# Four changes of order in a fused early-fusion transformer block: weight copies, layernorm steps, row matmuls, a bias add

## What was changed

Four things are moved; no operation but the bias add changes its size. ScalarE's four weight copies (`w_hi`) go behind the third batch's token copies, and one by one between the feed-forward weights' copies. In the second layernorm the rest of the first Newton step goes from period (4, 4) to (4, 3), and the two further steps from (5, 0) and (5, 1) to (4, 4) and (5, 0); the row that ends it stays at (5, 1). In the slots whose last period has no V or O use of the small bank, `max_row` comes after the second score step and its `top_tile`. The last batch's bias add, one operation on 128x1280 in slot 2, becomes five on 128x256 in slots 2 to 4, with the store in slot 5 and the load of the first batch's `h` behind `spread(5)`.

```diff
--- before.py
+++ after.py
@@ -365,7 +365,7 @@
             for S in range(SLOTS - 1):
                 b, s = divmod(S, PAIRS)
                 spread(S)
-                if S == 4:
+                if S == 5:
                     sp.wait_ge(late_stored, 16)
                     load_h(0)
                 if s == 5 and b:
@@ -443,12 +443,20 @@
             delta_low(0)
             for b in range(4, LATE):
                 store_tokens(b)
+            def late_tokens(n):
+                pool.wait_ge(xn_ready, TT * B)
+                hb = h_all[:, LATE * TT + n, :]
+                pool.tensor_tensor(hb, hb, bo_row[:, :], ALU.add).then_inc(bo_added, 1)
+
             pool.wait_ge(h_stored, 16 * LATE)
             for S in range(SLOTS):
-                if S == 2:
-                    store_tokens(LATE)
+                if S == 5:
+                    pool.wait_ge(bo_added, LATE + TT)
+                    pool.dma_start(h_dram[LATE].rearrange("j p d -> p j d"), h_all[:, LATE * TT:LATE * TT + TT, :]).then_inc(late_stored, 16)
                 for u in range(10):
                     half, j = divmod(u, TT)
+                    if (S, u) in ((2, 3), (2, 8), (3, 3), (3, 8), (4, 3)):
+                        late_tokens(2 * S + half - 4)
                     if j == 0:
                         if S + 1 < SLOTS:
                             (delta_low if half else delta)(S + 1)
@@ -679,11 +687,14 @@
                         project(p // 2, S + 2, p % 2)
                     if small_use(S, p):
                         small_fill(small_use(S, p))
-                    if p == 4 and S + 1 < SLOTS:
+                    early = small_use(S, p) and small_use(S, p)[0] in "VO"
+                    if p == 4 and S + 1 < SLOTS and early:
                         max_row(S + 1)
                     scores(N + 1)
                     if top_use(S, p, 1):
                         top_tile(*top_use(S, p, 1))
+                    if p == 4 and S + 1 < SLOTS and not early:
+                        max_row(S + 1)
                     for u in ATTENDS[p]:
                         if 10 * S + u >= 0:
                             attend(10 * S + u)
@@ -882,12 +893,14 @@
             for b in range(2):
                 for i in range(4):
                     copy_h(b, i)
-            act.wait_ge(wmul_ready, 1)
-            for i in range(4):
+            def weight_high(i):
                 dst = w_hi[i][:, :, :].rearrange("p k n -> p (k n)") if i < 3 else wo_hi[:, :, :].rearrange("p k n -> p (k n)")
                 fn(dst, w_raw[i][:, :], ACT.Copy, scale=wmul[:, i:i + 1]).then_inc(w_hi_ready, 1)
+
             for i in range(4):
                 copy_h(2, i)
+            act.wait_ge(wmul_ready, 1)
+            weight_high(0)
             for n in range(6):
                 copy_h(3 + n // 4, n % 4)
                 w, g = divmod(n, 2)
@@ -901,6 +914,8 @@
                         dst = ffn_hi[w][:, :].rearrange("p (f n) -> p f n", n=D)[:, 3 * g:3 * g + 3, m * 128:(m + 1) * 128]
                         src = ps[:, bank + m, 0:384].rearrange("p (f n) -> p f n", n=128)
                     fn(dst, src, ACT.Copy, scale=wmul[:, 4 + w:5 + w]).then_inc(ffn_hi_ready, 1)
+                if 1 <= n < 4:
+                    weight_high(n)
                 if n == 4:
                     normalise1(0)
 
@@ -1366,9 +1381,9 @@
                     first_guess(link2[b])
                 if (s, p) == (4, 2):
                     first_step_half(link2[b])
-                if (s, p) == (4, 4):
+                if (s, p) == (4, 3):
                     first_step_rest(link2[b])
-                if (s, p) in ((5, 0), (5, 1)):
+                if (s, p) in ((4, 4), (5, 0)):
                     next_step(link2[b])
                 if (s, p) == (5, 1):
                     rows2(b)
```

## What the kernel has to compute

```python
h = einsum('bhid,oi,od->bho', x, weighted_sum, weight)      # 8 x 512 x 256
h = concatenate([h, txt], axis=1)                           # 8 x 640 x 256
# attention: 16 heads of 64, softmax over 640 keys
n = layernorm(h)
Q, K, V = n @ W_Q + b_Q, n @ W_K + b_K, n @ W_V + b_V
h = h + softmax(Q K^T / 8) V @ W_O + b_O
# feed-forward: 768 wide; act_qdq rounds to 16 bits by the tensor's largest value,
# lpbq_dequant rounds weights to 4 bits in blocks of 32
n = act_qdq(layernorm(h))
up, gate = act_qdq(n @ dq(W_up).T), act_qdq(n @ dq(W_gate).T)
h = h + act_qdq(act_qdq(gate * qdq_u16(sigmoid(gate))) * up) @ dq(W_down).T
```

## Where the time went without the edit

| | before |
|---|---|
| median of 3 runs | 1961.93 us (1960.1 to 1963.29) |
| profiled execution, own time | 1961.76 us |
| span of the profile | 1960.0 us |
| TensorE (PE) busy | 1760.5 us (90%) |
| VectorE (DVE) busy | 1296.0 us (66%) |
| ScalarE (ACT) busy | 1148.6 us (59%) |
| GpSimd (POOL) busy | 1089.4 us (56%) |
| exponential, ACT L913, 640 of them | 794 ns mean |
| row matmul, PE L574, 320 of them | 219 ns median |
| score maximum, DVE L1297, 640 of them | 822 ns mean |
| Newton step's parts, DVE rs<-rs on 128x5 | 160 to 170 ns, at times over 1 us |

### One profiled run, no edit

One profiled execution on the slowest core, in us unless ns is written; L12 is line 12 of the kernel. 1 busy time (PEld: TensorE's weight loads), 2 busy tenths in 40 slices (PEclk: granted clock), 3 DMA queues, 4 the chain that ended last, 5 costly groups with the idle time before them and its releaser, 6 DMA issues.

```text
span 1960.0 us, 38838 instructions
## 1 busy us (share of the span) xinstructions
PE 1760.5 (90%) x14819; PEld 1021.2 (52%) x14819; DVE 1296.0 (66%) x2015; ACT 1148.6 (59%) x1806; POOL 1089.4 (56%) x766
## 2 busy tenths in 40 slices
PE   8798899999999999999999999999999879894079
PEld 7685444554555455455545544554555346662068
DVE  3986555567556665765665675557656549798976
ACT  0454566566666666666666566656656636697700
POOL 2034677666767666676767676666767710174100
PEclk9899999999999999999999999999999989997589
DMA  8340001000100100010001001000100100145624
GB/s 324 103 158 28 28 15 32 19 15 15 42 22 15 42 15 15 15 48 15 15 15 49 15 16 42 22 15 15 42 15 22 42 21 0 47 181 203 222 76 128
DMA packets 73076, 106.52 MB, mean 54 GB/s; under 512 B 26032, under 2 KB 47792, under 8 KB 72912
## 3 DMA queue, kind: packets, MB, share of 16 engines
q1 hardware_dynamic: 63280, 86.08, 13.5%
q10 hardware_dynamic: 7136, 9.44, 1.3%
q0 software_dynamic: 2496, 8.80, 1.3%
HBM read 72.17 MB, written 31.78 MB: 53 GB/s over the span
## 4 chain that ended last, share of the span: by engine, by line
PE 67%; DVE 14%; ACT 10%; issue 5%; DMA 2%; POOL 1%; ACTq 0%; DVEq 0%; SPq 0%; POOLq 0%
PE ps L608 16%; PE ps L622 14%; PE ps L564 10%; PE ps L642 5%; ACT probs L913 5%; PE ps L651 5%; PE ps L826 4%; PE ps L852 4%; PE ps L585 4%; DVE G L1579 2%; DVE umax L1582 2%; DMA wo_raw<-wo_t 2%; PE ps L633 2%; PE ps L520 1%; DVE nmax L1297 1%
## 5 line engine op out<-in xcount | busy, mean ns | idle before, releaser
L913 ACT ACTIVATE probs<-ps,sc 128x640 f32<-128x640 f32 x640 | 508.4, 794 | 490.9 <-PE ps L608 485.8
L1297 DVE TENSOR_REDUCE nmax<-ps 128x2 f32<-128x640 f32 x640 | 525.9, 822 | 360.9 <-PE ps L585 354.8
L466 POOL TENSOR_TENSOR psum_p<-psum_p,probs 128x640 f32<-128x640 f32 x384 | 615.3, 1602 | 238.6 <-ACT probs L913 223.1
L622 PE MATMUL ps<-probs,v_part 128*64 128x320 f32 x2560 | 418.6, 448 | 0.0
L466 POOL TENSOR_TENSOR psum_p<-probs 128x640 f32<-128x640 f32 x128 | 197.4, 1543 | 201.7 <-ACT probs L913 201.6
L622 PEld LDWEIGHTS ps<-probs,v_part 128*64 128x64 f32 x2560 | 156.0, 136 | 163.9 <-issue 81.6
L585 PE MATMUL ps<-KH,QH 64*128 64x320 f16 x1280 | 194.2, 300 | 27.2 <-DVE nmax L1297 26.5
L608 PE MATMUL ps<-QH,KL 64*128 64x320 f16 x1280 | 192.4, 297 | 0.0
L608 PE MATMUL ps<-QH,dk_hi 64*128 64x320 f16 x1024 | 159.4, 308 | 18.5 <-ACT probs L913 14.3
L608 PEld LDWEIGHTS ps<-QH,dk_hi 64*128 64x128 f16 x1024 | 49.2, 93 | 221.2 <-ACT probs L913 126.1
L608 PE MATMUL ps<-QL,dk_hi 64*128 64x320 f16 x1024 | 154.1, 298 | 0.0
(11 more groups left out here) (237 smaller groups left out, 3345.7 us busy)
## 6 DMA issues: line engine op xcount, KB each, us to landing
inv_all<-inv_scratch SPq DMA_DIRECT2D x126, 160.0 KB, 3.1
xbuf<-x_t SPq DMA_DIRECT2D x32, 512.0 KB, 3.6
u_scratch<-ubuf SPq DMA_DIRECT2D x48, 320.0 KB, 2.2
uin<-u_scratch SPq DMA_DIRECT2D x30, 512.0 KB, 4.1
h_scratch<-h_all POOLq DMA_DIRECT2D x8, 640.0 KB, 3.9
h<-h_scratch SPq DMA_DIRECT2D x8, 640.0 KB, 4.4
h_scratch<-h SPq DMA_DIRECT2D x8, 640.0 KB, 4.3
hin<-h_scratch SPq DMA_DIRECT2D x10, 512.0 KB, 5.1
```

What stands on the lines that cost most here:

```text
L466: pool.tensor_tensor(dst, src, probs[:, N % RING, :, :], ALU.add).then_inc(sum_done, 1)
L622: last = mm(av[64 * h:64 * h + 64, :], v_part[S // 2 % 2][:, j, c:c + 64], probs[:, N % RING, h, :], start=j == 0, stop=j == TT - 1)
L913: fn(probs[:, N % RING, :, :], score, ACT.Exp, scale=S_SCORE).then_inc(prob_ready, 1)
L1297: v.tensor_reduce(nmax[:, S % 2, 2 * t:2 * t + 2, half], peak, op=ALU.max, axis=AX.X, negate=True).then_inc(top_free, 1)
```

## A guess before measuring

In the attention slots TensorE, busy 90% of the span, was taken to set the end. Sum: 1961.9 - 12 (layernorm steps) - 4 (row matmuls) - 4 (bias) = 1942 us, range 1936 to 1952.

## Timing with the edit

Run time went down by 1.0%.

| | before | after |
|---|---|---|
| median | 1962.11 us (4 runs) | 1941.7 us (1941.32 to 1943.8, 4 runs) |
| ratio to before | | 0.9899, 95% interval 0.9882 to 0.9916 |
| span of the profile | 1960.0 us | 1939.9 us |
| TensorE busy | 1760.5 us | 1755.0 us |
| mean granted clock of TensorE | 0.963 | 0.967 |

The account below looks back on a forecast made before the run.

Parts of the forecast that it names:

- Layernorm steps: Period (5, 1): Newton step and row delay the next maximum, TensorE idles 2.17 us; over seven batches, net -12 us.
- 3 us given back: Periods the steps move to: VectorE has some slack, but tiny operations can stretch over 1 us beside GpSimd; 3 us lost.
- Row matmuls: 18 slots with the new order: second score step still waits for its exponential, so only 0.2 us each, -4 us.
- Bias tile by tile: Before the next slot's key differences on GpSimd: 2.89 us add delays ScalarE, VectorE, then TensorE; about -4 us, once.
- Weight halves: Start: TensorE's 7.5 us wait for token copies goes, but VectorE works to about 90 us and TensorE waits anyway; 0 us.
- The way to a slower kernel: Steps in (4, 4), (5, 0) stretch, costing 28 us against 20 saved, near 1970 us; slower 0.03, within 0.2% 0.05.

## Looking back

### Why the prediction was right, and where it was right by luck

The forecast was 1942 us; the kernel takes 1941.7 us, 20.4 us less than before (ratio 0.9899, 0.9882 to 0.9916). The main cause is the Newton steps of the second layernorm. Moved alone they gave 1948.11 us against 1963.28, a ratio of 0.9927 (0.9911 to 0.9944): 15.2 us between the medians, 14.3 us by the ratio. The forecast named what waits for what rightly; that its total came within 0.3 us is luck, since it left out the clock of TensorE and priced the moved steps too low, and the two cancelled.

**Layernorm steps, forecast 12 us, as 15 us of waits that go less 3 us given back.** The wait was named rightly: in period (5, 1), the second of the five periods of slot 5, a Newton step and the row after it kept VectorE for 4.05 us, and TensorE waited for the next score maximum. It was there in each of seven batches, 2.17 us in six and 1.34 us in the last, 14.4 us and not 15. But two further sizes inside the term were off and cancelled. The 3 us given back were too little: the step that moved to (4, 4), the last period of slot 4, takes 2.8 us there and TensorE waits 1.06 us behind it in each batch, 7.4 us. So the waits fell only by 7.0 us. And the price of the clock was left out: in four of seven batches TensorE's granted clock fell from 2.4 to 1.2 GHz around the end of the 2.17 us of waiting (0.86 on average over 12 us there), which cost 1.5 us each; with 1.06 us of waiting it never fell (1.00). Together that is 13.0 us; from one slot's row of maxima to the next, slot 5 became 12.7 us shorter in the seven batches. With the steps moved but the last one left at (5, 1), both waits stood in each batch, 1.06 and 2.17 us, and the kernel took 1966.78 us against 1961.75, slower than before (ratio 1.0029, 1.0018 to 1.0041). So what counts is the work in the period of the wait, and not how the steps as a whole are spread.

The tiny operations stretch beside GpSimd. In the slots of the kernel before, all 37 of VectorE's operations on the inverse root (`rs`, 128x5) that took over 1 us ran beside an operation of GpSimd, and none of the 59 that took under 0.2 us began in the midst of one. At (4, 4) in the kernel after, the second part of the step took 1.39 us, and ended when GpSimd's sum did:

```profile
453.23 1.57 POOL L474 TENSOR_TENSOR psum_p<-psum_p,probs 128x640 f32<-128x640 f32 x1 [0.74 <-ACT probs L928]
```

The sum began at 453.23 and lasted 1.57 us, to 454.80; the part of the step ran from 453.43 to 454.82. The Trainium skill, "SBUF — State Buffer", section "SBUF: two separate sides", says that VectorE and GpSimd hold a pair of ports in turn, each for a whole instruction, and that an operation of VectorE with two inputs in SBUF needs them against a GpSimd operation that reads SBUF. By that rule, the trace agrees: 1.39 instead of 0.17 us, as long as the sum went on.

**Row matmuls, forecast 4 us.** The order was read rightly. The second score step, put first, waits for its exponential instead: in the second batch's slot 3 the wait of 0.98 us for the columns became one of 0.76 us for the exponential. That is 0.21 us a slot and 3.8 us over 18 slots in the trace. Alone, however, it did not show in the time: 1962.56 us, ratio 0.9996 (0.9986 to 1.0005). Beside the moved layernorm steps and the split bias add it did: with all three the kernel took 1942.32 us (ratio 0.9901) and without the row matmuls 1945.42 us (ratio 0.9917, on another chip), with spans of 1940.3 and 1944.0 us.

**Bias tile by tile, forecast 4 us.** The chain was read rightly, but for one link: GpSimd's 2.89 us add, and the store of 0.87 us that GpSimd issued behind it, held back the key differences, then ScalarE, VectorE and TensorE. The forecast priced the add; the change moves the store as well, and without both the key differences start 4.1 us earlier. With the add in five parts TensorE's wait of 3.72 us became 0.46 us, and the slot was 5.3 us shorter; 3.3 of that is the wait, and the clock goes with the rest: over the 12 us there it was 0.76 in the kernel before and 1.00 with the add split. Alone it did not show in the time either: 1962.49 us, ratio 0.9995 (0.9985 to 1.0004). Beside the moved layernorm steps the slot was 4.6 us shorter than with these alone. The time says less: the ratio was 0.9917 (0.9900 to 0.9933) against 0.9927, some 2 us.

**Why two gains in the trace gave no time alone.** As long as the wait of 2.17 us at (5, 1) stood, the clock fell in a varying number of the seven batches: four in the profile of before, five with the row matmuls moved, six with the bias add split. At 1.5 us each two or three falls more or less are as large as the gains; with the bias add split the last batch's wait was 0.84 us longer besides. The mean clock of ten runs with the row matmuls moved had a median of 0.961 against 0.963 before, and with the bias add split the fastest runs are those with the highest clock (1958.61 us at 0.964, 1964.87 us at 0.961). The Trainium skill, "TensorE: Matmul & The Clock Gate", section "What's actually happening", says that the same kernel runs a different number of matmuls at the low clock from run to run, depending on the phase of the clock gate at its start. The runs agree in so far as one kernel's mean clock differs between them (0.960 to 0.963 with the row matmuls moved); where in the kernel it differs they do not show. Why the falls should be more frequent with these two parts, and not merely vary, is not settled, and that the falls are what hid the two gains is argued from these profiles and mean clocks. It is borne out by the kernels whose clock never fell in a slot 5, in which both gains are there.

**Weight halves, forecast nothing.** Right. VectorE works from 42 to 95 us with one gap, 0.57 us at 50 us; the 7.5 us wait of TensorE became waits for VectorE of 2.0 and 4.2 us. With ScalarE's weight copies put back in their old place the kernel took 1942.32 us against 1941.7.

**The way to a slower kernel**, that the moved steps stretch and make TensorE wait 2 us in each of two periods, was there in part: 1.06 us in one of the two, and nothing in the other, where the step took 1.2 us.

### What to carry to other kernels

Where one engine's maximum gates the busiest engine each period, count the small chained work in each period against that period's slack, and move what stands behind the longest wait first: here 4 us of tiny operations in one period cost 2.17 us of waiting and, in four batches of seven, 1.5 us of clock. Price a moved chain by its stretched length where it will land (2.8 us in one period and 1.2 us in the other, not 0.5), not by its operations' plain durations. A gain of 3 to 5 us can be plain in the trace, between two passes of an instruction that each slot has once, and absent from the time while the clock still falls in a number of places that varies, so take the wait that makes it fall out first, and judge the small parts on top of that.

### What the runs showed of the hardware

A wait of 2.17 us in a stretch where TensorE is otherwise at work went with a fall of the granted clock in some batches and not in others, with the same work around it: in 4 of 6, 5 of 6, 6 of 7 and 2 of 6 places in four kernels' profiles. The falls began between 0.3 us before and 1.2 us after the end of the wait. Waits of 1.34 us in the same place went with none in 3, and waits of 1.06 us in the last period of slot 4 with none in 35 (five kernels, seven batches each). The wait of 3.7 us in slot 2 of the first batch went with a fall in each of the four kernels that had it. A fall in slot 5 was short and cost 1.5 us.

An operation of VectorE on 128x5 took 0.15 to 0.17 us between GpSimd's operations and up to 1.45 us beside one.
